# A four-layer block on one core: a prologue reordered, with weights quantised in two parts

**Profiler page.** The page is one execution under the profiler, slowest core; times in us unless marked ns, Lnnn a source line. Parts: engine busy times, 40 slices in busy tenths (PEclk is TensorE's granted clock), DMA queues, the critical chain, the costliest instruction groups (busy, mean ns, idle before and its releaser), DMA issues.

```text
span 513.5 us, 5803 instructions
## 1 busy us (share of the span) xinstructions
PE 341.2 (66%) x1417; PEld 211.8 (41%) x1417; DVE 327.2 (64%) x700; ACT 181.3 (35%) x397; POOL 372.3 (73%) x298
## 2 busy tenths in 40 slices
PE   5954705788988988987375187667766677776600
PEld 2513603434434444434155175445444445543400
DVE  4889999899999989999677963222222222222203
ACT  1797801635444434532512023222222222222200
POOL 3119995589999999999311358888888888888760
PEclk9977755779999989999665599887888887889965
DMA  6900020155746334341000339888888888865567
GB/s 172 376 35 6 1 68 13 50 167 164 216 159 209 122 106 129 116 124 41 0 0 2 140 90 225 187 181 190 190 181 185 189 184 187 177 130 92 87 71 239
DMA packets 56311, 66.79 MB, mean 130 GB/s; under 512 B 6306, under 2 KB 45010, under 8 KB 56034
## 3 DMA queue, kind: packets, MB, share of 16 engines
q1 hardware_dynamic: 42832, 47.59, 30.4%
q0 software_dynamic: 12288, 18.88, 20.9%
q10 hardware_dynamic: 1170, 0.08, 0.2%
HBM read 53.36 MB, written 13.17 MB: 130 GB/s over the span
## 4 chain that ended last, share of the span: by engine, by line
POOL 22%; issue 20%; DVE 20%; DMA 18%; PE 12%; ACT 6%; ACTq 1%; DVEq 0%; POOLq 0%; SPq 0%
DMA ssm<-routed,idx 13%; POOL sums L600 7%; DVE bank L1242 6%; POOL ssm L592 4%; PE bank L1060 2%; DMA arena<-in_L_ffn_w_proj 2%; PE bank L1087 2%; POOL ssm L545 2%; DVE ssm L1247 2%; DVE ffn L1252 2%; POOL B_rest L505 2%; PE bank L1023 1%; PE bank L1073 1%; PE bank L934 1%; POOL ssm L503 1%
## 5 line engine op out<-in xcount | busy, mean ns | idle before, releaser
L600 POOL DMA_INDIRECT sums<-ssm,idx x64 | 101.5, 1586 | 24.1 <-issue 17.4
L1349 DVE COPY ssm<-bank 128x256 f32<-128x256 f32 x64 | 27.1, 424 | 128.8 <-PE bank L1060 128.8
L545 POOL TENSOR_TENSOR ssm<-ssm,bc_buf 128x512 f32<-128x512 f32 x64 | 80.7, 1271 | 6.4 <-DVE ssm L1247 6.4
L592 POOL DMA_INDIRECT ssm<-routed,idx x64 | 64.0, 1000 | 26.3 <-issue 12.8
L1247 DVE TENSOR_TENSOR_SCAN ssm<-ssm,bank 128x512 f32<-128x512 f32 x64 | 78.1, 1221 | 3.8 <-ACT ssm L730 1.6
L1087 PE MATMUL bank<-arena,ssm 128*128 (+1 forms) x256 | 68.7, 399 | 8.0 <-DVE ssm L1349 6.4
L1060 PE MATMUL bank<-ident,ssm 128*128 128x128 f32 x128 | 33.5, 349 | 51.3 <-DMA ssm<-routed,idx 51.2
L1087 PEld LDWEIGHTS bank<-arena,ssm 128*128 128x128 f32 x256 | 47.5, 220 | 33.8 <-issue 30.3
L797 ACT ACTIVATE ssm<-bank 128x256 f32<-128x256 f32 x64 | 24.5, 383 | 88.4 <-PE bank L1073 88.2
L730 ACT ACTIVATE ssm<-delta,A_sb 128x510 f32<-128x510 f32 x64 | 44.5, 714 | 18.2 <-DVE ssm L1247 17.3
L1060 PEld LDWEIGHTS bank<-ident,ssm 128*128 128x128 f32 x128 | 21.7, 210 | 65.3 <-DMA ssm<-routed,idx 63.4
(11 more groups left out here) (205 smaller groups left out, 620.8 us busy)
## 6 DMA issues: line engine op xcount, KB each, us to landing
bc_buf<-c_rows SPq DMA_DIRECT2D x64, 256.0 KB, 3.2
arena<-in_L_ffn_gate_proj SPq DMA_DIRECT2D x32, 192.0 KB, 3.3
arena<-in_L_ffn_up_proj SPq DMA_DIRECT2D x32, 192.0 KB, 4.0
arena<-in_L_ffn_down_proj SPq DMA_DIRECT2D x32, 192.0 KB, 4.4
sums<-zero_f SPq DMA_DIRECT2D x1, 2304.0 KB, 14.1
arena<-in_L_ffn_w_gate_up SPq DMA_DIRECT2D x1, 2048.0 KB, 8.5
routed<-xw SPq DMA_DIRECT2D x1, 1280.0 KB, 4.4
x_res<-in_x SPq DMA_DIRECT2D x1, 1024.0 KB, 7.3
```

The lines of the kernel that those rows point to most:

```text
L545: pool.tensor_tensor(prod[:, k % 4, :], hs[:, k % 3, :], C_buf[:, k % NCB, :], ALU.mult).then_inc(s.prod_ok, 1)
L592: pool.indirect_dma_start(out=xe[:, k, :], out_offset=None, in_=routed, in_offset=bass.IndirectOffsetOnAxis(ap=idx2[:, k, 0:1], axis=0)).t ...
L600: pool.indirect_dma_start(out=sums, out_offset=bass.IndirectOffsetOnAxis(ap=idx2[:, k, 1:2], axis=0), in_=ye[:, k, :], in_offset=None, com ...
```

**Old kernel.**

| | before |
|---|---|
| median of 3 runs | 518.01 us (515.74 to 518.69) |
| profiled execution, its time | 515.58 us |
| its span | 513.5 us |
| TensorE busy | 341.2 us (66%) |
| VectorE (DVE) busy | 327.2 us (64%) |
| ScalarE (ACT) busy | 181.3 us (35%) |
| GpSimd (POOL) busy | 372.3 us (73%) |
| granted TensorE clock, mean | 0.83 |

**Reference program.**

```python
x = x + tanh(g_xattn[0]) * attention_mix(layernorm(x), ctx, Wq, bq, Wk, bk)   # softmax over ctx, applied to layernorm(x)
x = x + tanh(g_ffn[0])   * ternary_ffn(layernorm(x), w_gate_up, w_proj)
x = x + tanh(g_xattn[1]) * selective_scan(ctx, layernorm(x), ...)             # z = layernorm(x)
x = x + tanh(g_ffn[1])   * mixture_of_experts(layernorm(x), ...)              # 64 experts, 8 per token

def ternary_quant(w, g=64):                      # in bf16
    scale = clip(mean(abs(w_g), -1), 1e-8)       # one scale for each group of 64
    q = clip(round(w_g / scale), -1, 1)
    return w + ((q * scale) - w)

# selective_scan, for channel e, state n, time l:
u     = silu(conv(in_proj @ ctx) + conv_b)
dt, B, C = split(x_proj @ u)
delta = softplus(dt_proj @ dt + dt_proj_b)
state = state * exp(delta * A) + (delta * u) * B
y     = sum_n(state * C) + D * u ; y = y * silu(z)
```

**Change tried.**

- The weights are quantised in two parts of 4096 and 2048 columns, and their loads no longer wait for the small loads.
- ACT writes the scales out to full width (`spread`), so that VectorE's passes read two plain bf16 operands; the mask is computed from the rest (scale minus absolute value) by a comparison, and the rest is then turned back by an addition.
- The multiplication of the attention by the reciprocal sums goes from ACT to POOL; the second layer norm's application goes from VectorE to ACT; the middle part of the split input goes from VectorE to ACT.
- The first subtraction of B's parts goes from POOL to VectorE.
- TensorE transposes the attention before it makes the projection `xdbl`, and the quantised gate and up weights before the normalised tokens.
- ACT does the two Signs before the logarithm of delta.
- The two sums that make delta (lines 517 and 520 before) stay on POOL.

```diff
@@ sync
-            sp.wait_ge(s.ld_cols, 64)
@@ gpsimd
+            pool.wait_ge(s.att_r, 1)
+            for j in range(NT):
+                pool.tensor_scalar(att[:, j, :], att[:, j, :], rasum[:, j:j + 1], None, ALU.mult).then_inc(s.att_n, 1)
+
             pool.wait_ge(s.xd_sb, 2)
             pool.tensor_copy(B_parts[0:XR, :], xdbl[:, :]).then_inc(s.parts_ok, 1)
-            pool.wait_ge(s.parts_ok, 4)
-            pool.tensor_tensor(B_rest[0:XR, :], xdbl[:, :], B_parts[0:XR, :], ALU.subtract).then_inc(s.parts_ok, 1)
...
@@ scalar
+            act.wait_ge(s.ld_quant, 16)
+            act.activation(q_abs[:, q_cols[0]], q_raw[:, q_cols[0]], ACT.Abs).then_inc(s.q_cast, 1)
             for k in range(4):
                 act.wait_ge(s.qk_ps, k + 1)
...
-            act.activation(q_abs, q_raw, ACT.Abs).then_inc(s.q_cast, 1)
+            act.activation(q_abs[:, q_cols[1]], q_raw[:, q_cols[1]], ACT.Abs).then_inc(s.q_cast, 1)
...
+            def spread(part2):
+
+                act.wait_ge(s.q_scales, 2 * part2 + 2)
+                if part2 == 0:
+                    act.wait_ge(s.en_ps, 1)
+                act.activation(vg[:, q_groups[part2], :], over_group(part2), ACT.Copy).then_inc(s.q_mat, 1)
+
+            spread(0)
+            for j in range(NT):
+                act.wait_ge(s.en_max, 2 * (j // 2) + 2)
+                act.activation(att[:, j, :], ..., ACT.Exp, ...).then_inc(s.att_exp, 1)
 
             for h in halves:
                 act.wait_ge(s.conv, 4 * h + 4)
                 act.activation(u[:, h, :], u[:, h, :], ACT.Silu).then_inc(s.u_sb, 1)
...
+            spread(1)
+            for b in range(B):
+                act.wait_ge(s.attT_ps, b + 1)
+                act.activation(attT[...], bank[1 + b][...], ACT.Copy).then_inc(s.attT_sb, 1)
...
-            for j in range(NT):
-                act.wait_ge(s.att_r, 1)
-                act.activation(att[:, j, :], att[:, j, :], ACT.Copy, scale=rasum[:, j:j + 1]).then_inc(s.att_n, 1)
...
+            for part2 in range(2):
+                act.activation(q_sign[:, q_cols[part2]], q_raw[:, q_cols[part2]], ACT.Sign).then_inc(s.q_sg, 1)
             for h in halves:
                 act.wait_ge(s.sp_exp, h + 1)
                 act.activation(Cbc[:, h, :], delta[:, h, :], ACT.Ln, bias=1.0).then_inc(s.sp_ln, 1)
...
-            act.activation(q_sign, q_raw, ACT.Sign).then_inc(s.q_sg, 1)
...
+            for j in range(NT):
+                act.wait_ge(s.nmr_ok, j // 4 + 1)
+                act.activation(xn[j], x_res[:, j, :], ACT.Identity, bias=nmr[:, j:j + 1], scale=rstd[:, j:j + 1]).then_inc(s.xn_sb, 1)
...
+                act.wait_ge(s.q_step, 10)
+                act.activation(xs[:, 0, kc, c], bank[1 + k][:, :], ACT.Copy).then_inc(s.xs_hi, 1)
...
+                act.activation(xs[:, 1, kc, c], xnT[:, kc, c], ACT.Copy).then_inc(s.xs_mid, 1)
@@ tensor
+            for b in range(B):
+                for kh in halves:
+                    for qh in halves:
+                        pe.wait_ge(s.att_n, 2 * b + qh + 1)
+                        ins = pe.transpose(bank[1 + b][...], att[:, 2 * b + qh, kh * P:kh * P + P], ident[:, :])
+                ins.then_inc(s.attT_ps, 1)
+
             for c in range(2):
                 pe.wait_ge(s.xn1T_sb, c + 1)
...
@@ vector
+            def rest_and_mask(part2):
+
+                t = q_cols[part2]
+                dve.wait_ge(s.q_mat, part2 + 1)
+                dve.tensor_tensor(q_v[:, t], q_v[:, t], q_abs[:, t], ALU.subtract).then_inc(s.q_step, 1)
+                dve.wait_ge(s.q_step, 2 * part2 + 1)
+                dve.tensor_tensor(q_m[:, t], q_v[:, t], q_abs[:, t], ALU.is_lt).then_inc(s.q_step, 1)
...
+                dve.tensor_tensor(q_v[:, t], q_v[:, t], q_abs[:, t], ALU.add).then_inc(s.q_step, 1)
...
+                dve.tensor_tensor(q_sign[:, t], q_sign[:, t], q_m[:, t], ALU.mult).then_inc(s.q_step, 1)
+                dve.wait_ge(s.q_step, 2 * part2 + 7)
+                dve.tensor_tensor(q_r[:, t], q_v[:, t], q_sign[:, t], ALU.mult).then_inc(s.q_step, 1)
+
+            convolve(0)
+            scales(0)
...
+            convolve(1)
+            scales(1)
             dve.wait_ge(s.att_exp, NT)
             dve.reciprocal(rasum[:, :], asum[:, :]).then_inc(s.att_r, 1)
-
-            dve.wait_ge(s.q_scales, 3)
-            dve.tensor_tensor(q_m..., qg, over_group(1), ALU.is_gt).then_inc(s.q_scales, 1)
-            dve.wait_ge(s.en_ps, NT)
-            dve.tensor_tensor(q_nd..., qg, over_group(0), ALU.subtract).then_inc(s.q_ndd, 1)
+            rest_and_mask(0)
+            rest_and_mask(1)
+            restored(0)
+            restored(1)
+
+            dve.wait_ge(s.parts_ok, 4)
+            dve.tensor_tensor(B_rest[0:XR, :], xdbl[:, :], B_parts[0:XR, :], ALU.subtract).then_inc(s.b_rest, 1)
...
+            statistics(2, x1, s.x1_sb, lambda: quantised(0))
+            mean_over_deviation(2, 0)
+            mean_over_deviation(2, 1)
+            quantised(1)
```

More of the change, by code:

```diff
@@ L101, in __init__ @@
         self.q_scales = sem("q_scales")
-        self.q_ndd = sem("q_ndd")
+        self.q_mat = sem("q_mat")
         self.attT_ps = sem("attT_ps")
@@ L145, in __init__ @@
         self.xn2T_ps = sem("xn2T_ps")
-        self.q_done = sem("q_done")
+        self.b_rest = sem("b_rest")
         self.xs_hi = sem("xs_hi")
@@ L185, in __init__ @@
         self.m_xT = sem("m_xT")
-        self.q_rd = sem("q_rd")
-        self.q_ms = sem("q_ms")
+        self.q_step = sem("q_step")
+        self.xs_mid = sem("xs_mid")
         self.hpart_ok = sem("hpart_ok")
@@ L230, in build @@
         xin = sb("xin", [P, 2, B, L + DC - 1])
-        att = part(xin[:, 0, 0, 0:1], (L, NT), (1, L))
         skip_diag = part(xin[:, 0, 0, 0:1], (P, 2), (1, P), offset=TOK)
@@ L255, in build @@
         hT = [ffn[:, 0], part(xin[:, 0, 0, 0:1], (1, 512), offset=TOK + 2 * P)]
-        xdbl = ffn[0:XR, 0:2].rearrange("p a b -> p (a b)")
+        att = wguT[:, :, :].rearrange("p a b -> p (a b)").bitcast(F32).rearrange("p (j m) -> p j m", m=L)
+        xdbl = part(wpT[0:XR, 0, 0:1], (1, TOK))
         attT = ffn[:, 0:4].rearrange("p a (b m) -> p (a b) m", m=L)
@@ L266, in build @@
         q_sign = xs[:, :, :, :].rearrange("p a b c -> p (a b c)")
-        q_r = arena[:, NQ // 2:NQ].bitcast(BF16)
+        q_r = q_abs
         ssm_flat = ssm[:, :, :, :].rearrange("p a b c -> p (a b c)")
-        q_nd = ssm_flat[:, 0:NQ // 2].bitcast(BF16)
+        q_v = ssm_flat[:, 0:NQ // 2].bitcast(BF16)
         q_m = ssm_flat[:, NQ // 2:NQ].bitcast(BF16)
+        q_cols = (slice(0, 16 * D), slice(16 * D, NQ))
         NG = NQ // GROUP
         qg = q_abs.rearrange("p (g n) -> p g n", n=GROUP)
+        vg = q_v.rearrange("p (g n) -> p g n", n=GROUP)
+        q_groups = (slice(0, 16 * D // GROUP), slice(16 * D // GROUP, NG))
         q_sum = sb("q_sum", [P, NG])
-        q_scale = sb("q_scale", [P, 2, NG], BF16)
+        q_scale = sb("q_scale", [P, NG], BF16)
         stats = sb("stats", [P, NT, 6])
@@ L339, in build, with over_group @@
         res = xnT[:, :, :].rearrange(tiles, d=D)
-        def over_group(k):
-            return part(q_scale[:, k, 0:1], (1, NG), (0, GROUP))
+        def over_group(part2):
+            g = q_groups[part2]
+            return part(q_scale[:, g.start:g.start + 1], (1, g.stop - g.start), (0, GROUP))
         s = Semaphores(sem)
@@ L499, in _ @@
             pool.tensor_copy(sel[:, :, :], part(sel_row[:, 0:1], (1, DS), (0, P))).then_inc(s.parts_ok, 1)
+            pool.wait_ge(s.att_r, 1)
+            for j in range(NT):
+                pool.tensor_scalar(att[:, j, :], att[:, j, :], rasum[:, j:j + 1], None, ALU.mult).then_inc(s.att_n, 1)
             pool.wait_ge(s.xd_sb, 2)
             pool.tensor_copy(B_parts[0:XR, :], xdbl[:, :]).then_inc(s.parts_ok, 1)
-            pool.wait_ge(s.parts_ok, 4)
-            pool.tensor_tensor(B_rest[0:XR, :], xdbl[:, :], B_parts[0:XR, :], ALU.subtract).then_inc(s.parts_ok, 1)
+            pool.wait_ge(s.b_rest, 1)
+            pool.tensor_copy(B_parts[64:XR, :], B_rest[64:XR, :]).then_inc(s.parts_ok, 1)
             pool.wait_ge(s.parts_ok, 5)
-            pool.tensor_copy(B_parts[64:XR, :], B_rest[64:XR, :]).then_inc(s.parts_ok, 1)
+            pool.tensor_tensor(B_rest[96:XR, :], B_rest[96:XR, :], B_parts[96:XR, :], ALU.subtract).then_inc(s.parts_ok, 1)
             pool.wait_ge(s.parts_ok, 6)
-            pool.tensor_tensor(B_rest[96:XR, :], B_rest[96:XR, :], B_parts[96:XR, :], ALU.subtract).then_inc(s.parts_ok, 1)
+            pool.tensor_copy(B_parts[96:XR, :], B_rest[96:XR, :]).then_inc(s.parts_ok, 1)
             pool.wait_ge(s.parts_ok, 7)
-            pool.tensor_copy(B_parts[96:XR, :], B_rest[96:XR, :]).then_inc(s.parts_ok, 1)
-            pool.wait_ge(s.parts_ok, 8)
             for h in halves:
@@ L532, in _ @@
                 kc, c = k % 2, slice((k // 2) * 512, (k // 2) * 512 + 512)
-                pool.wait_ge(s.xs_rest, 2 * k + 2)
+                pool.wait_ge(s.xs_mid, k + 1)
```

(108 more changed lines are left out.)

**Estimate beforehand.** The prediction took a serial prologue before the scan, which began at 98.71 us, to bound the kernel. Its sequential steps put the scan near 104 us, 5 us late, cut to 3.5 us for overlap: 521.5 us, range 512 to 527.

**Effect.** Change in run time: +1.5%.

| | before | after |
|---|---|---|
| median (10 runs each) | 515.8 us (514.22 to 518.69) | 523.64 us (522.49 to 526.51) |
| ratio to before | 1 | 1.0148, 95% interval 1.0123 to 1.0173 |
| span of the profiled execution | 513.5 us | 521.1 us |
| first and last scan step start | 98.7 and 238.3 us | 107.4 and 246.8 us |
| VectorE busy | 327.2 us | 310.7 us |

The kernel became slower by 1.48%. VectorE does 16.5 us less work, and still the scan starts 8.7 us later; its last step starts 8.5 us later and the span is 7.6 us longer. So the whole loss is made in the prologue.

A forecast was written before the change was run, and what follows sets the result against it.

The forecast's parts named there:

- The step that POOL and VectorE wait for each other: In the prologue: instructions of POOL and VectorE on SBUF take turns, one waiting out the other; change adds three such places.
- The estimate that the multiplies end near 51 us: Attention multiplies on POOL: eight at 0.6 us each, starting near 36 us, alternate with six VectorE passes worth 10 us.
- The estimates from there: Delta's chain after the multiplies: exponential ends near 66 us, Sign and table load until 73, POOL's sums end at 85.
- a forecast 10: Last stretch before the scan: evictions and the first decay need about 10 us after 94 us.
- the deduction for overlap: Final step of the forecast: some sequential steps may overlap more, so 3.5 us late is taken instead of 5.
- The sum of the rows: Whole prologue added up as sequential steps: scan starts near 104 us, 5 us late.
- The way to faster that was named: Attention multiplies slip through without waiting, delta's chain starts 10 us sooner, scan near 94 us, time 513 us; faster: chance 0.25.

**Why the prediction was right.**

The forecast was 521.5 us (512 to 527), slower than before; 523.64 us were measured, 1.48% above the kernel before. The mechanism was right. That the time came so near is in part luck: the forecast added 3.5 us to 518.01 us, the median of the three runs known then, and ten runs put the kernel before at 515.8 us. The loss itself was 7.8 us, more than twice the 3.5 us.

**The main cause of the measured outcome.** The change moved the eight multiplications of the attention by its reciprocal sums from ACT to POOL, at the moment when VectorE makes six quantising passes, and put the projection that leads to delta behind their transposes on TensorE. The multiplies ended at 50.2 us instead of 41.15, and the projection, whose input is ready at 36.6 us, began at 50.97 (30.55 before). With VectorE's passes held back until the multiplies were done, they took 7.25 us instead of 14.93 and the kernel was 7.1 us faster, level with the kernel before (ratio 1.0011). With the multiplies back on ACT it was 10.4 us faster (0.9946). With the projection and the input of delta put ahead of the transposes, and the multiplies as slow as ever (14.94 us), it was 15.7 us faster (0.9844). So the wait of 14.4 us ahead of the projection is the cause; of it, some 7 us are POOL waiting for VectorE, and the rest is the multiplies' own time.

**A second cost on the same chain.** The two Signs ahead of the logarithm hold it up by 5.4 us. With them behind it, the scan started 5.3 us sooner and the kernel took 517.69 us (ratio 1.0011). The measured loss is a balance: a projection 20.4 us late on one side (14.4 us of waiting, and about 6 us by which its input itself came later), and on the other 11.7 us, the Signs' cost already taken off, that the rest of the change won back between the projection and the scan. This is why undoing one of them alone can already cancel the loss.

**The step that POOL and VectorE wait for each other: right.** It was read from the subtraction on POOL that lasted 8.31 us and ended after VectorE's pass. The Trainium skill, page "SBUF — State Buffer", section "Who interferes with whom", says that a VectorE instruction with two inputs in SBUF contends with a GpSimd instruction that reads SBUF; that fits this trace: the same eight multiplies took 14.93 us beside such passes and 7.25 us without. For small instructions on POOL the waiting was one-sided: VectorE's passes lost only 0.4 us.

**The estimate that the multiplies end near 51 us: right in sum, wrong in its parts.** It took 0.6 us for one, a quarter of the time of a four times wider pass, and strict alternation with the six passes. Alone one takes 0.92 us, and no strict alternation happened: only three were done by 45.3 us, when VectorE was nearly through. The sum came out all the same, and that is luck: the price of one multiply was too low by a third, but three of them had slipped in while the passes ran, which took 10.7 us in all, and the other five were done 4.4 us after the last pass.

**The estimates from there: right to a microsecond as far as the sums on POOL that make delta.** Forecast and measured: end of the exponential of delta 66 and 66.5 us, start of the logarithm 73 and 73.1 us. The sums were to end at 85 us and ended at 87.55, mostly because two turns of VectorE, not one, fell among them (4.16 and 4.28 us instead of 2.34). The last quantising pass was to end near 94 us and ended at 96.98, most of which is the lateness of the sums; a four-column operation of the norm also took 2.31 us beside a product on POOL, against 0.16 us for the one before it. From there to the scan it was 10.4 us for a forecast 10.

**The step that was mis-sized: the deduction for overlap.** The sum of the rows gave a scan at 104 us, 5 us late, and 1.5 us were then taken off because "some may overlap more". No mark from the exponential on came early; the sums on POOL alone came 2.6 us late. The scan came at 107.4 us, 8.7 us late, and the loss was 7.8 us where 3.5 us had been forecast. The sum before the deduction was nearer.

**The way to faster that was named** was that the multiplies slip through without waiting, scan near 94 us, 513 us in all. It was tried in effect by holding VectorE back: the projection began 8.5 us and the scan 9.4 us sooner, near the 10 us forecast, but the scan started at 97.9 us, and the kernel took 517.78 us, level with the kernel before (1.0011). The condition and its worth were right. The 94 us was about 4 us too early, most of it because the rest of the chain had been put 3.4 us too short (scan at 104 us against 107.4 us).

**What to carry to other kernels.**

A piece of work moved to an idle engine isn't free if its instructions there have to wait out those of a busy one: look in the profile before the change for instructions that last far longer than the shortest of their shape (here a 128x1024 sum on POOL of 5.34 us among others of 2.34 us), and see what the neighbour did meanwhile. Then ask what stands behind it in the order of the engine that consumes it: here eight slow multiplies cost little once an independent projection was issued ahead of them (509.32 us). A small net loss can be the balance of large terms, and undoing a single one shows its size, not what it is of the whole.

**What the runs showed of the hardware.**

- The waiting was lopsided for small instructions. Beside the multiplies, VectorE's six passes took 10.81 us in sum (2.24, 2.45, 1.21, 1.30, 3.61); with the multiplies on ACT they took 10.40 us (2.24, 2.29, 1.22, 1.23, 3.42). VectorE lost 0.4 us and POOL 7.7 us. With wide instructions on POOL (128x1024, 2.34 us), VectorE lost about a full turn: the 4096-column product took 4.31 us in place of about 2.3. The Trainium skill, page "SBUF — State Buffer", section "Who interferes with whom", calls the port pair that the two engines share an exclusive lock, and has the loser fully blocked for the whole instruction where VectorE runs in a two-port mode; for VectorE instructions with two inputs in SBUF, such as these, it says only that they contend. The wide case looks like such a lock, while the small multiplies, 0.92 us each alone, did not hold VectorE that long.
- On POOL a 128x256 multiply by a column took 0.92 us alone and a 128x1024 operation on two tensors 2.34 us, so a quarter of the width cost two fifths of the time.
- The projection met a slower or a faster TensorE. Between 35.3 and 50.3 us of the changed kernel TensorE was busy for 4.62 us, in short pieces with waits between them, and its granted clock was 0.50, the 1.2 GHz level; while the projection then ran, from 50.97 to 57.06 us, the mean was 0.59, between that level and 2.4 GHz, and it took 6.09 us. With the multiplies on ACT the transposes ahead of it ran without a gap from 38.21 us; the projection had 0.90 and took 4.00 us. That is 2.1 of the 2.2 us by which the scan in that run came sooner than its multiplies explain. A late start alone does not decide it: in the kernel before, the projection began at 30.55 us after 4.97 us of idle TensorE and took 5.78 us at 0.63.
